# Layer 1's convolution and state products from float16 high and low parts

**Trace summary.** How to read it: one execution, slowest core, us unless ns; L and a number is a source line. 1 busy time by engine, 2 the same in 40 slices (tenths; PEclk the granted TensorE clock), 3 DMA queues, 4 the chain that set the end, 5 groups by cost and what they waited for, 6 DMA issues and landing times. The chain is left out here.

```text
span 3825.8 us, 73036 instructions
## 1 busy us (share of the span) xinstructions
PE 3422.8 (89%) x29584; PEld 2056.7 (54%) x29584; DVE 2088.4 (55%) x2904; ACT 1601.5 (42%) x1585; POOL 1308.6 (34%) x1053
## 2 busy tenths in 40 slices
PE   6999967888888888889699999999999999969995
PEld 2444423444444444445367776776667676744442
DVE  5666658787877888788212544264326432551123
ACT  4232316766767767677222333233223322321123
POOL 4010117887878888789200011001100110010001
PEclk9999988999999999999899999999999999989998
DMA  5333231112123121221587667767766777626697
GB/s 196 134 144 126 99 139 51 56 46 106 57 88 108 46 105 52 89 90 45 177 272 281 249 229 247 269 261 237 263 231 262 246 262 243 223 90 213 211 326 276
DMA packets 233579, 654.63 MB, mean 171 GB/s; under 512 B 23028, under 2 KB 111732, under 8 KB 205608
## 3 DMA queue, kind: packets, MB, share of 16 engines
q1 hardware_dynamic: 203440, 537.44, 40.5%
q0 software_dynamic: 29456, 112.21, 7.7%
q10 hardware_dynamic: 360, 0.37, 0.0%
HBM read 479.69 MB, written 169.86 MB: 170 GB/s over the span
## 5 line engine op out<-in xcount | busy, mean ns | idle before, releaser
L587 POOL TENSOR_TENSOR exp_lo<-exp 128x1024 bf16<-128x1024 f32 x512 | 1017.5, 2016 | 212.0 <-ACT exp L843 210.9
L898 DVE TENSOR_REDUCE max_parts<-ps_s 128x1 f32<-128x512 f32 x1024 | 654.9, 682 | 197.5 <-PE ps_s L678 190.0
L843 ACT ACTIVATE exp<-ps_x,score_scale 128x1024 f32<-128x1024 f32 x512 | 559.2, 1109 | 130.3 <-PE ps_x L700 121.9
L1253 PE MATMUL ps_x<-x_pair,w_qkv_high 128*128 128x512 f16 x1536 | 461.9, 383 | 32.8 <-DMA x_pair<-x_low 29.8
L678 PE MATMUL ps_s<-k_int,q_int 128*128 128x512 bf16 x1024 | 358.7, 400 | 84.9 <-DVE max_parts L898 54.3
L1284 PE MATMUL ps_x<-rows_of_x,tap_band 64*64 64x256 f32 x7680 | 425.8, 379 | 0.9 <-issue 0.9
L1476 DVE STREAM_TRANSPOSE conv<-conv_of_x 128x1024 f32<-128x1024 f32 x96 | 185.0, 1928 | 397.6 <-ACT conv_of_x L1410 395.7
L700 PE MATMUL ps_x<-q_int,k_int 128*128 128x512 bf16 x1024 | 320.7, 396 | 80.3 <-ACT x_high_stage L818 40.6
L1464 DVE STREAM_TRANSPOSE rows_of_x<-qkv 128x1024 f32<-128x1024 f32 x96 | 190.3, 1982 | 359.4 <-ACT qkv L1368 245.7
L1284 PEld LDWEIGHTS ps_x<-rows_of_x,tap_band 64*64 64x64 f32 x7680 | 318.5, 132 | 104.8 <-issue 3.3
L716 PE MATMUL ps_o<-v_int,exp 128*128 128x65 bf16 x4096 | 328.5, 196 | 38.0 <-DVE o_t L929 33.0
(11 more groups left out here) (160 smaller groups left out, 5297.5 us busy)
## 6 DMA issues: line engine op xcount, KB each, us to landing
x_pair<-x_high SPq DMA_DIRECT2D x96, 1024.0 KB, 5.1
x_pair<-x_low SPq DMA_DIRECT2D x96, 1024.0 KB, 8.2
tap_band<-tap_table_scr SPq DMA_DIRECT2D x384, 170.0 KB, 3.4
qk_scr<-qkv_stage SPq DMA_DIRECT2D x64, 512.0 KB, 2.6
k_relu_t_scr<-k_relu_t POOLq DMA_DIRECT2D x64, 512.0 KB, 7.3
k_relu_t_back<-k_relu_t_scr SPq DMA_DIRECT2D x64, 512.0 KB, 7.8
att_high_in<-att_high_scr SPq DMA_DIRECT2D x32, 1024.0 KB, 6.0
att_low_in<-att_low_scr SPq DMA_DIRECT2D x32, 1024.0 KB, 8.3
```

Source lines behind the costliest of these rows:

```text
L587: nc.gpsimd.tensor_tensor(ex_lo[j][:], ex[j][:], ex[j][:].bitcast(BF16)[:, 1::2], ALU.subtract).then_inc(lo_made, 1)
L843: nc.scalar.activation(ex[j][:], flat(xslot(b, key, first)[:]), ACT.Exp, scale=keep["score_scale"][:]).then_inc(x_evac, 1)
L898: nc.vector.tensor_reduce(part[h % 2][:, u // 2, u % 2:u % 2 + 1], ps_s[u % 2][:], AX.X, ALU.max).then_inc(s_max, 1)
L1253: last = nc.tensor.matmul(slot(key)[:, half, :], wt[u % 2][:, t, :], xt[m % 2][:, t, half * HALF:(half + 1) * HALF], start=(t == 0 and i = ...
```

**Starting point.**

| | before |
|---|---|
| median of three runs | 3827.09 us |
| profiled execution | 3827.92 us, span 3825.8 us |
| TensorE (PE) busy | 3422.8 us, 89% of the span |
| VectorE (DVE) busy | 2088.4 us, 55% |
| ScalarE (ACT) busy | 1601.5 us, 42% |
| mean granted clock of TensorE | 0.966 |

**Computes.**

```python
qkv = jnp.einsum('oc,bchw->bohw', w_qkv, x)                    # 1536 channels
y = conv 5x5, depthwise, padding 2 (qkv, w_dw)                 # one filter for each channel
agg = jnp.einsum('gok,bgkhw->bgohw', w_pw, y in groups of 8)
qkv_ms = jnp.concatenate([qkv, agg], axis=1)                   # 128 heads of 3 x 8 channels
q, k = relu(q), relu(k); v1 = concatenate([v, 1])
vk = jnp.einsum('bhdn,bhen->bhde', v1, k)                      # the state of a head
out = jnp.einsum('bhde,bhen->bhdn', vk, q); out = out[:-1] / (out[-1:] + 1e-15)
out = w_proj @ out; batch norm over images and pixels; + x
```

**Modification.** Every float32 operand of the convolution and of the state product is replaced by two float16 tiles, a high part and the rest. Three of the four products are kept: high x high, high x low and low x high.

- The taps are scaled by 256 and split by GpSimd at the start, into a table of two parts. A tap load brings one of the two parts of a band: 8 loads of half the bytes where there were 4.
- ScalarE writes the projected tile as float16 and, for K and V, a second time as float32 for TensorE's transpose. VectorE subtracts to get the low part and transposes both parts into the image. The tile's PSUM slot is free after VectorE's subtraction.
- A chunk of the convolution now has half as many pixel rows, so there are 16. The high taps stream high and low rows side by side (512 columns), the low taps stream the high rows (256 columns) into the first half. ScalarE copies the second half of the slot out and VectorE adds the first half to it.
- k and v of the state product get a low part by a VectorE subtraction from PSUM. The staging tile for k, which held two images in float32, is one tile with both parts.

```diff
-        table = sb("tap_table", [P, 12, 5, BAND])
+        dwp = [sb(f"w_depthwise_part{i}", [P, 12 * TAPS], FP16) for i in range(2)]
+        table = sb("tap_table", [P, 2, 12, 5, BAND], FP16)
...
-    CHUNKS = 8
+    CHUNKS = 16
+    BANDS = CHUNKS // 2
...
-        img = sb("rows_of_x", [P, SIDE, B, PAD])
-        tap = [sb(f"tap_band{i}", [P, 2, 2 * 5 * BAND]) for i in range(TBUF)]
+        rh = [sb(f"qkv1_high{i}", [P, N], FP16) for i in range(2)]
+        rl = sb("qkv1_low", [P, N], FP16)
+        img = sb("rows_of_x", [P, SIDE, 2 * B, PAD], FP16)
+        tap = [sb(f"tap_band{i}", [P, 2, 2, 2 * 5 * BAND], FP16) for i in range(TBUF)]
...
-        kT = [sb(f"k_relu_t{i}", [P, NB, P]) for i in range(2)]
-        kTl = [sb(f"k_relu_t_back{i}", [P, NB, P]) for i in range(2)]
-        vT = [sb(f"v_t{i}", [P, NB, VK]) for i in range(2)]
+        kT = sb("k_relu_t", [P, 2, N], FP16)
+        kTl = [sb(f"k_relu_t_back{i}", [P, 2, NB, P], FP16) for i in range(2)]
+        vT = [sb(f"v_t{i}", [P, 2, NB, VK], FP16) for i in range(2)]
...
 # SyncE, load_taps
-                    for g in range(4):
-                        src = bass.AP(io["tap_table"].tensor, (m // CHUNKS * 4 + g) * TABLE + c * 10 * BAND,
-                                      [[1, 32], [TABLE // 2, 2], [1, 10 * BAND]])
-                        sp.dma_start(tap[m % TBUF][32 * g:32 * (g + 1)], src).then_inc(tap_in[m % TBUF], 16)
+                    for a in range(2):
+                        for g in range(4):
+                            first = a * (48 * TABLE + 64) + (m // BANDS * 4 + g) * TABLE + c * 10 * BAND
+                            src = bass.AP(io["tap_table"].tensor, first, [[1, 32], [TABLE // 2, 2], [1, 10 * BAND]])
+                            sp.dma_start(tap[m % TBUF][32 * g:32 * (g + 1), a], src).then_inc(tap_in[m % TBUF], 16)
...
 # TensorE, conv
-                    for il in range(2):
-                        for dy in range(5):
+                    for dy in range(5):
+                        for part in ((0, 1) if dy == 0 else (1, 0)):
                             for g in range(2):
                                 for h in range(2):
-                                    lhsT = bands[64 * g:64 * (g + 1), h, 5 * il + dy, 0:2 * SIDE]
+                                    rows = img[64 * g:64 * (g + 1), 16 * h + c, 0:B if part else 2 * B, dy:dy + SIDE]
                                     last = nc.tensor.matmul(
-                                        slot(key)[64 * h:64 * (h + 1), g, il * 256:(il + 1) * 256], lhsT,
-                                        img[64 * g:64 * (g + 1), 16 * h + 2 * c + il, :, dy:dy + SIDE],
-                                        start=(dy == 0), stop=(dy == 4))
+                                        slot(key)[64 * h:64 * (h + 1), g, 0:256 if part else HALF],
+                                        bands[64 * g:64 * (g + 1), part, h, 5 * (c % 2) + dy, 0:2 * SIDE], rows,
+                                        start=(dy == 0 and part == 0), stop=(dy == 4 and part == 0))
...
 # TensorE, products
                     for i in range(NB):
-                        last = nc.tensor.matmul(ps_kv[:, 0:VK], kTl[n % 2][:, i, :], vT[b % 2][:, i, :],
-                                                start=(i == 0), stop=(i == NB - 1))
+                        for m, (kp, vp) in enumerate(((0, 0), (0, 1), (1, 0))):
+                            last = nc.tensor.matmul(ps_kv[:, 0:VK], kTl[n % 2][:, kp, i, :], vT[b % 2][:, vp, i, :],
+                                                    start=(i == 0 and m == 0), stop=(i == NB - 1 and m == 2))
...
 # ScalarE, qkv, to_k and convolved
-                    last = nc.scalar.activation(raw[b % 2][:], flat(slot(key)[:]), ACT.Copy, scale=1.0 / W_SCALE)
-                    if u % 3 == Q:
+                    nc.scalar.activation(rh[b % 2][:], flat(slot(key)[:]), ACT.Copy, scale=1.0 / W_SCALE)
+                    if u % 3 != Q:
+                        last = nc.scalar.activation(raw[b % 2][:], flat(slot(key)[:]), ACT.Copy, scale=1.0 / W_SCALE)
+                    else:
...
-                    if n >= 2:
-                        act.wait_ge(k_stored[n % 2], 16 * (n // 2))
-                    nc.scalar.activation(kT[n % 2][:].rearrange("p i c -> p (i c)"), flat(slot(key)[:]), ACT.Relu).then_inc(act_evac, 1)
+                    if n >= 1:
+                        act.wait_ge(k_stored, 16 * n)
+                    nc.scalar.activation(kT[:, 0, :], flat(slot(key)[:]), ACT.Relu).then_inc(kv_high, 1)
...
-                    nc.scalar.activation(cx[:, :, 2 * c:2 * c + 2, :].rearrange("p g i n -> p g (i n)"), slot(key)[:],
-                                         ACT.Copy).then_inc(act_evac, 1)
+                    nc.scalar.activation(cx[:, :, c, :], slot(key)[:, :, 256:HALF], ACT.Copy,
+                                         scale=1.0 / W_SCALE).then_inc(conv_low, 1)
...
 # VectorE, by_x and three new functions
-                    dve.wait_ge(act_evac, act_no["qkv", u, b] + 1)
+                    key = ("qkv", u, b)
+                    m = B * u + b
+                    dve.wait_ge(act_evac, act_no[key] + 1)
+                    if m > 0:
+                        dve.wait_ge(img_made, m)
+                    nc.vector.scalar_tensor_tensor(rl[:], flat(slot(key)[:]), 1.0 / W_SCALE, rh[b % 2][:],
+                                                   ALU.mult, ALU.subtract).then_inc(dve_evac, 1)
                     if b == 0 and u > 0:
                         dve.wait_ge(x_ready, ring["conv", u - 1, CHUNKS - 1] + 1)
-                    nc.vector.transpose(img[:, :, b, 2:2 + SIDE].rearrange("p c y -> p y c"),
-                                        pixels(raw[b % 2][:])).then_inc(img_made, 1)
+                    nc.vector.transpose(img[:, :, b, 2:2 + SIDE].rearrange("p c y -> p y c"), pixels(rh[b % 2][:]))
+                    dve.wait_ge(dve_evac, dve_no[key] + 1)
+                    nc.vector.transpose(img[:, :, B + b, 2:2 + SIDE].rearrange("p c y -> p y c"),
+                                        pixels(rl[:])).then_inc(img_made, 1)
+
+                def convolved(u, c):
+                    key = ("conv", u, c)
+                    dve.wait_ge(conv_low, CHUNKS * u + c + 1)
+                    nc.vector.scalar_tensor_tensor(cx[:, :, c, :], slot(key)[:, :, 0:256], 1.0 / W_SCALE, cx[:, :, c, :],
+                                                   ALU.mult, ALU.add).then_inc(dve_evac, 1)
+
+                def low_k(key, n):
+                    dve.wait_ge(kv_high, half_no[key] + 1)
+                    nc.vector.scalar_tensor_tensor(kT[:, 1, :], flat(slot(key)[:]), 0.0, kT[:, 0, :],
+                                                   ALU.max, ALU.subtract).then_inc(dve_evac, 1)
+
+                def low_v(key, n):
+                    dve.wait_ge(kv_high, half_no[key] + 1)
+                    nc.vector.tensor_tensor(vT[n % 2][:, 1, :, 0:P], flat(slot(key)[:]).rearrange("p (i c) -> p i c", c=P),
+                                            vT[n % 2][:, 0, :, 0:P], ALU.subtract).then_inc(dve_evac, 1)
```

More of the change, by code:

```diff
@@ L95, in norm_and_qkv @@
         table_filled = sem("b_table_filled")
+        dw_parts = sem("b_dw_parts")
         table_out = sem("b_table_out")
@@ L355, in fill_table @@
                     pool.wait_ge(dw_in, 16)
-                    pool.wait_ge(table_cleared, 1)
-                    for g in range(4):
[L358 to L362, removed]
+                    flat_dw = dw[:].rearrange("p u y -> p (u y)")
@@ new lines, in fill_table @@
+                    nc.gpsimd.tensor_scalar(flat_dw, flat_dw, W_SCALE, None, ALU.mult).then_inc(dw_parts, 1)
+                    pool.wait_ge(dw_parts, 1)
+                    nc.gpsimd.tensor_copy(dwp[0][:], flat_dw).then_inc(dw_parts, 1)
+                    pool.wait_ge(dw_parts, 2)
+                    nc.gpsimd.tensor_tensor(dwp[1][:], flat_dw, dwp[0][:], ALU.subtract).then_inc(dw_parts, 1)
+                    pool.wait_ge(dw_parts, 3)
+                    pool.wait_ge(table_cleared, 1)
@@ L363, in fill_table @@
+                    for a in range(2):
+                        for g in range(4):
+                            rows = slice(32 * g, 32 * (g + 1))
+                            first = 29 + SIDE * (g % 2)
+                            for e in range(5):
+                                last = nc.gpsimd.tensor_copy(table[rows, a, :, :, first + e],
+                                                             dwp[a][rows].rearrange("p (u y x) -> p u y x", y=5, x=5)[:, :, :, e])
                     last.then_inc(table_filled, 1)
@@ L364, in fill_table @@
                     pool.wait_ge(table_filled, 1)
[L365 to L369, removed]
@@ L371, in _ @@
-                nc.gpsimd.memset(table[:].rearrange("p u y k -> p (u y k)"), 0.0).then_inc(table_cleared, 1)
+                    for a in range(2):
+                        start = a * (48 * TABLE + 64)
+                        for u in range(12):
```

(76 more changed lines are left out.)

20 lines of the change are left out of this document (10 added, 10 removed).

**Effect.** Run time went up by 19.0%.

The changed kernel takes 4550.04 us (median of four runs, 4546.58 to 4553.92) against 3823.86 us before: a ratio of 1.1896, interval 1.188 to 1.1913. It is 726 us slower, where 3902 us was predicted. The profiled execution took 4553.92 us, its span is 4551.9 us.

What follows compares the result with a forecast made beforehand. TensorE was taken to pace the convolutions, and VectorE with three PSUM slots to limit the steps. Losses and gain, 53 + 38 + 36 + 36 - 88 = +75 us, gave about 3902 us, range 3820 to 4030.

Steps and rivals of the forecast that it cites:

- The failed step: In K and V units, two float16 transposes replace one float32 transpose of 1.98 us, each estimated at half its time.
- The fallback in the prediction: If float16 transposes in K and V units cost as much as float32 ones, the kernel takes 4020 to 4040 us.
- The chain of slots: In K steps, the turn back waits for the slot holding k's low part: 12.8 us, costing 53 us over 24 steps.
- Q units: The subtraction lies ahead of the division that frees the next slot: 1.2 x 32 = 38 us lost.
- V units and the first K unit: k's single staging tile makes about 10.4 us per step: some 20 us more over V units, 16 in the first K unit.
- The convolution: TensorE's convolution of a unit falls from 35.33 to 28 us, giving back 88 us over 12.
- Later convolution starts: Later transposes hold back each convolution's start by 3 us, 36 us over 12.
- The state products: State products, 2.13 us per image, would save 0.5 us each, but sit in steps that get another limit.

**Why the prediction was wrong.**

It had the direction and the mechanism, and one term that was far too small; three smaller terms missed as well. Predicted were 3902 us (3820 to 4030), measured 4550.

Some words first. The stage that was changed runs in K, V and Q units of eight steps, one for each image, and then a convolution; a stretch is what lies between two convolutions. Its stages pass through three PSUM slots in a fixed order, and each waits until the one three places before it was copied out.

**The failed step: "two float16 transposes, which I estimate at half the float32 time each".** That was 0.99 us each. They took 4.76 and 4.94 us, five times as long. The estimate looked at the size of an element. What counts is how it is written: the image is written down columns, one element every 1152 bytes, and alone on VectorE a float16 transpose of 1024 elements takes 4.58 us in that way and 1.14 us when it writes along rows, while a float32 one takes 1.75 us down the same byte stride. The fallback in the prediction, float16 as slow as float32 and 4020 to 4040 us, was too mild as well. **The scattered 2-byte writes are the main cause:** with the two parts paired into 4-byte words and moved by one float32 transpose, the kernel took 3952 us, 598 us less; with float16 transposes that write rows it took 3956 us.

Both come within 54 us of the 3902 us that the prediction reached by assuming 2 us for the pair of transposes. That closeness is in part luck: with paired words the convolutions gave back 23 us and not 88 and the V units lost 24 us more than was said, while the 36 us said for later convolution starts hardly showed.

**The chain of slots held.** Two copies, a subtraction, the transposes and k's low part, then the turn back (the transpose of the outputs on TensorE) and the next projection were to give K steps of 12.8 us. With paired words a K step is 12.97 us, and the three later K stretches cost 52 us, where 53 was said. With 9.3 us of transposes in that same chain the step is 21.83 us. That chain is why VectorE, busy for 70% of the whole span and 75% of the part with the convolutions (1573.6 of 2097 us), could slow TensorE down: TensorE waits about 8 us for it in such a step. The lower clock comes on top, 0.80 granted where it was 1.00 before; it follows the pauses. An estimate from the two timelines: the step grew by 8.9 us from paired words to the changed kernel (21.83 - 12.97), the transposes by 7.1 (8.93 against 1.84 us from the start of the first to k's low part), and the matmuls at the lower clock by about 2.0 (turn back 1.97 against 1.09, projection 6.35 against 5.18). No run separates the clock's share.

**Q units:** 38 us for the subtraction ahead of the division. With paired words the four Q stretches cost 38 us.

**V units and the first K unit:** about 20 and 16 us for the single tile of k. With paired words the V stretches cost 44 us, and giving k two tiles again took 50 off them. The wait was placed rightly and its size was half of the true one. The store of k was taken at 7.3 us; with paired words most stores in three of the V units took 7.4 to 10.0 us, and those stretches 94 to 96, while in the other V unit most took 3.2 to 3.8 us and its stretch 83.9. The first K unit cost 9 us, and none with two tiles.

**The convolution:** 28 us was said and 88 us gained. It takes 32.6 us in the changed kernel (391.7 / 12), a gain of 34. The matmuls themselves need about 28: 80 of them take 3.52 us when nothing stops them, and there are 640. The prediction gave 1.5 us to VectorE's additions and the doubled tap loads together. In the changed kernel TensorE stood idle for 65.4 us before matmuls of the convolution, 43.2 of them for GpSimd, which finishes each tap band once its loads have landed:

```profile
L1314 PE MATMUL ps_x<-rows_of_x,tap_band 64*64 64x512 f16 (+1 forms) x7680 | 334.9, 328 | 65.4 <-POOL tap_band L1160 43.2
```

With paired words and half as many loads of twice the bytes, the twelve convolutions took 35 us less than with paired words alone, and the idle time fell from 30.5 to 3.6 us.

**Later convolution starts:** 36 us, because later transposes were to hold them back. The traces do not show that. With paired words the last transpose ended 5 to 11 us ahead of the convolution in eleven of twelve units, and 8 to 11 us before the change. From a unit's last step to its convolution (the last turn in K and V, the last projection in Q) it took 16 us more than before, summed over twelve units, and 5 with two k tiles; this lies inside the stretches above.

**The state products:** the prediction gave them 0.5 us each and let none of it count. Their matmuls do save it: 138.4 us before and 106.5 with paired words and two k tiles, for 64 products. The V stretches of that kernel are 6 us shorter than those of before, so there some of it seems to count. No run took it apart.

What is left slow without the scattered writes: about 129 us. The single k tile is 65 to 69 of them (without layer 0 in the profiled executions, and by the medians) and the number of tap loads about 31, each taken away alone. Both together were not tried, and the kernel with two k tiles, the fastest of these, is still 60 us slower than the one before.

**What to carry to other kernels.**

Cost a changed element type by its access pattern too, not by its bytes: halving the element size can make a scattered VectorE write 2.6 times slower (2.30 against 0.89 us for a copy of 1024 elements at a stride of 1152 bytes). Two halves that travel together can be kept as one 4-byte word, moved by one instruction, and read apart by TensorE at a stride of two elements. TensorE paid for that stride here: 3.90 us for 80 matmuls against 3.52. And before a float32 product on a busy TensorE is traded for work on an engine that is 55% busy, follow the ring of slots once round: here, what VectorE did ahead of freeing a slot was added to every K step.

**What the runs showed of the hardware.**

Written down columns, 1024 elements per partition take VectorE 0.89 us (copy) and 1.75 us (transpose) in float32, and 2.30 and 4.58 us in float16, with every other engine idle; written along rows a transpose takes 1.14 us in both types. Reading float16 down columns costs far less than writing them: 1.79 us against 4.58. All this is for one stride, 1152 bytes.

The Trainium skill says, in SBUF — State Buffer, section Door 1, that SBUF has lines of 16 bytes, and that each access which crosses to a new line pays a penalty. The runs agree for transposes, which cost more down columns than along rows; no copy along rows was run. By that rule alone both types cross a line with every element here and would pay alike; measured, float16 pays 3.4 us over its row time and float32 0.6, and the measurement decides.

The Trainium skill says, in Vector Engine (DVE) Microarchitecture Reference, section 3.8, that the transposing array sustains one element per cycle per lane. A fixed rate per element is what the runs show along rows in both types, and in float16 from dense tile to dense tile: 1.14 us for 1024 elements (1.1 ns each). Down columns that rate is not reached, at 1.75 us in float32 and 4.58 us in float16, and there the measurement decides.

TensorE read the image at a stride of two elements with some loss: in runs without a stop, 80 matmuls of the convolution took 3.8 to 4.0 us with paired words, and 3.4 to 3.5 us with the dense image. So did whole convolutions: 29.9 us for 640 matmuls with paired words and four loads, where the dense image would allow 28.2 (an estimate, 8 x 3.52).

On SyncE's queue the number of tap loads counted beside their bytes: 64 loads of 85 KB took 34.5 us of it in a convolution, and 32 loads of 170 KB 28.7 us.
